# Moving the side work of a fused deformable convolution and expert layer to other slots of its software pipeline

## The edit

The amount of computation, the tiles and the rings are the same. What moves:

- FETCH, 0 and RESULT of a block stay where they are to each other, but SUMMED goes from 2 to 4 steps and STORED from 3 to 5; a chunk's blocks begin 4 steps later, and the first iteration of its joins is figured anew. The last join is in iteration 48 where it was 49.
- Ranking's results and spreading become a stage R of their own, 10 groups behind. GpSimd spreads one row set after each of the gathers 13 to 20 (before: two after each of the gathers 32 to 35), fills ends after 21 and 22, and collects after 21, 23, ... 35 (before: 4, 6, ... 18).
- ScalarE computes first corners 3 pairs ahead (before: 2).
- The second part of the join, on TensorE, ScalarE and SyncE, goes to the next iteration (stage W, pairs 1, 3, 5 and the store at 7; before: 13 to 17).
- VectorE, TensorE and ScalarE get new pairs for most side work.
- The scratch tile more shares the memory of shifts.

```diff
-LAG_P, LAG_X, LAG_B, LAG_M = 2, 7, 8, 9
+LAG_P, LAG_X, LAG_B, LAG_M, LAG_R = 2, 7, 8, 9, 10
+LEAD = 3
...
-        ready = (FIRST[c] + n - 1 + LAG_M + 1) * PAIRS + 8
+        ready = (FIRST[c] + n - 1 + LAG_R) * PAIRS + 12
...
-        done = (step + 8) // PAIRS + 1
+        done = (step + PAIRS - 1) // PAIRS
...
-FETCH, RESULT, SUMMED, STORED = -2, 1, 2, 3
+FETCH, RESULT, SUMMED, STORED = -2, 1, 4, 5
...
+        more = shifts[:].rearrange("p q k t e -> p (q k t e)")[:, 0:E * KMOST].rearrange("p (e k) -> p e k", e=E)
...
-            return dict(on, O=i in JOINS)
+            return dict(on, O=i in JOINS, W=i - 1 in JOINS)
...
-                    if j == 17 and on["O"]:
-                        o = JOINS.index(i)
+                    if j == 7 and on["W"]:
+                        o = JOINS.index(i - 1)
                         sp.wait_ge(s_o, CC * o + CC)
                         sp.dma_start(out[o], outT[:]).then_inc(s_out, 16)
...
-                    if 7 <= s < 7 + ZROWS // ZDMAS and chunk_over:
-                        fill_ends(s - 7)
-                    if 4 <= s < 4 + 2 * SLOTS and s % 2 == 0 and on["O"]:
-                        collect((s - 4) // 2)
-                    if s == 11 and on["M"]:
+                    if 13 <= s < 13 + SLOTS and on["R"]:
+                        spread(s - 13)
+                    if s == 17 and on["M"]:
                         rsqrt_tiles()
-                    if s == 21 and on["A"]:
+                    if s == 19 and on["A"]:
                         rsqrt_channels()
-                    if s >= SAMP - SLOTS // 2 and on["M"]:
-                        for k in range(TOP):
-                            spread(TOP * (s - SAMP + SLOTS // 2) + k)
+                    if 21 <= s < 21 + ZROWS // ZDMAS and chunk_over:
+                        fill_ends(s - 21)
+                    if 21 <= s < 21 + 2 * SLOTS and s % 2 and on["O"]:
+                        collect((s - 21) // 2)
...
                 if g == 0:
-                    first_corner(0)
-                    first_corner(1)
+                    for pair in range(LEAD):
+                        first_corner(pair)
...
-                        if PAIRS * g + j + 2 < PAIRS * groups:
-                            first_corner(PAIRS * g + j + 2)
-                    if j == 11 and on["M"]:
+                        if PAIRS * g + j + LEAD < PAIRS * groups:
+                            first_corner(PAIRS * g + j + LEAD)
+                    if j == 16 and on["M"]:
...
-                    if j in (15, 17) and on["O"]:
-                        o, cc = JOINS.index(i), (j - 15) // 2
+                    if j in (3, 5) and on["W"]:
+                        o, cc = JOINS.index(i - 1), (j - 3) // 2
...
-                    if j == 8 and on["M"]:
+                    if j == 1 and on["R"]:
+                        between = place_tokens()
+                    if j == 2 and on["R"] and ends_chunk(r):
+                        between = list_blocks()
+                    if j == 9 and on["P"]:
+                        between = place_samples()
+                    if j == 12 and on["P"]:
+                        between = place_weights()
+                    if j == 13 and on["M"]:
                         between = top2()
-                    if j == 12 and on["M"]:
-                        between = place_tokens()
-                    if j == 13 and on["P"]:
-                        between = place_samples()
-                    if j == 14 and on["P"]:
-                        between = place_weights()
-                    if j == 15 and on["M"] and ends_chunk(m):
-                        between = list_blocks()
                     if on["B"]:
                         blend(j, between)
-                    if j in (10, 12, 13, 14, 17) or not on["B"]:
+                    if j in (1, 5, 10, 12, 15) or not on["B"]:
                         for _ in between:
                             pass
...
-                    if j == 1 and on["M"]:
+                    if j == 3 and on["M"]:
                         finish_tile(TILES - 1, m)
-                    if j == 4 and on["M"]:
+                    if j == 7 and on["M"]:
                         norm_tiles()
-                    if on["B"] and j in (8, 11, 16):
-                        finish_tile((8, 11, 16).index(j), g)
+                    if on["B"] and j in (8, 12, 17):
+                        finish_tile((8, 12, 17).index(j), g)
-                    if j == 6 and on["A"]:
+                    if j == 4 and on["A"]:
                         channel_stats()
-                    if j in (3, 5, 7, 10) and on["O"]:
-                        mix_tile((3, 5, 7, 10).index(j))
+                    if j in (10, 12, 14, 16) and on["O"]:
+                        mix_tile((j - 10) // 2)
-                    if j == 11 and on["P"]:
+                    if j == 8 and on["P"]:
                         for _ in take_offsets():
                             pass
```

More of the change, by code:

```diff
@@ L326, in build @@
         N_PAD = 4 + (FILLS if images > 1 else 0)
-        last = max(JOINS[-1], (BEGINS[-1] + STORED) // PAIRS) + 1
+        last = max(JOINS[-1] + 1, (BEGINS[-1] + STORED) // PAIRS) + 1
         assert LAG_X - LAG_P + 1 == FILLS
@@ L333, in active @@
             on = {s: 0 <= i - lag < groups
-                  for s, lag in (("A", 0), ("P", LAG_P), ("X", LAG_X), ("B", LAG_B), ("M", LAG_M))}
-            return dict(on, O=i in JOINS)
+                  for s, lag in (("A", 0), ("P", LAG_P), ("X", LAG_X), ("B", LAG_B), ("M", LAG_M), ("R", LAG_R))}
+            return dict(on, O=i in JOINS, W=i - 1 in JOINS)
         def iterate(body):
@@ L479, in body @@
             def body(i, on):
-                a, x, g, m = i, i - LAG_X, i - LAG_B, i - LAG_M
+                a, g, m, r = i, i - LAG_B, i - LAG_M, i - LAG_R
                 def rsqrt_tiles():
@@ L496, in spread @@
                 def spread(k):
-                    pool.wait_ge(s_slot, m + 1)
+                    pool.wait_ge(s_slot, r + 1)
                     choice, t = k // TILES, k % TILES
                     nc.gpsimd.indirect_dma_start(
-                        z_rows, bass.IndirectOffsetOnAxis(slot[:, m, choice, t:t + 1], 0),
-                        z[:, m % 2, t], None).then_inc(s_scat[m % 2], 16)
+                        z_rows, bass.IndirectOffsetOnAxis(slot[:, r, choice, t:t + 1], 0),
+                        z[:, r % 2, t], None).then_inc(s_scat[r % 2], 16)
                 def fill_ends(n):
-                    pool.wait_ge(s_zidx, chunk_of(m - 1) + 1)
+                    pool.wait_ge(s_zidx, chunk_of(r) + 1)
                     nc.gpsimd.indirect_dma_start(
@@ L523, in collect @@
                         bass.IndirectOffsetOnAxis(yslot[:, o, choice, t:t + 1], 0)).then_inc(s_ygot[t], 16)
-                chunk_over = 0 < m <= groups and ends_chunk(m - 1)
+                chunk_over = on["R"] and ends_chunk(r)
                 if not on["B"]:
@@ L530, in body @@
                         rsqrt_tiles()
+                    if on["R"]:
+                        for k in range(SLOTS):
+                            spread(k)
                     if chunk_over:
@@ L536, in body @@
                             collect(k)
-                    if on["M"]:
-                        for k in range(SLOTS):
-                            spread(k)
                     return
@@ L655, in body @@
                                        (ps_m if on["B"] else ps_conv[q])[:]).then_inc(s_a_raw, 1)
-                    if j in (5, 6) and on["M"]:
-                        cc = j - 5
+                    if j in (8, 9) and on["M"]:
+                        cc = j - 8
                         act.wait_ge(s_zt_t, CC * m + cc + 1)
@@ L660, in body @@
                         nc.scalar.copy(zT[:, cc], ps_n[:]).then_inc(s_zt, 1)
-                    if j == 9 and on["P"]:
+                    if j == 3 and on["P"]:
                         act.wait_ge(s_p_conv, p + 1)
@@ L667, in body @@
                         nc.scalar.copy(shifted[64:96, :, 0:HW - 1], ps[64:96, :, 1:HW]).then_inc(s_p_shift, 1)
-                    for q in range(2) if on["A"] and j == 11 and not on["B"] else (j - 12,) \
-                            if on["A"] and j in (12, 13) and on["B"] else ():
+                    for q in range(2) if on["A"] and j == 10 and not on["B"] else (j - 10,) \
+                            if on["A"] and j in (10, 11) and on["B"] else ():
                         act.wait_ge(s_a_back, 2 * a + q + 1)
@@ L688, in body @@
                             "p (c w) -> p c w", c=CC), 0.0).then_inc(s_a_rows, 1)
-                    if j == 14 and on["O"]:
-                        o = JOINS.index(i)
+                    if j == 1 and on["W"]:
+                        o = JOINS.index(i - 1)
                         act.wait_ge(s_ct_t, o + 1)
@@ L827, in place_tokens @@
                 def place_tokens():
[L828 to L832, removed]
+                    then = chain(s_top, TOPS, r, 16)
```

(65 more changed lines are left out.)

11 lines of the change are left out of this document (2 added, 9 removed).

## The program it belongs to

```python
xn = ln_c(x)                                   # normalized over the 256 channels
pout = conv2d(xn, p_weight) + p_bias           # 3x3, 27 outputs: 9 dy, 9 dx, 9 masks
py, px = base + k + offset                     # a sampling point for each pixel and tap
sampled = bilinear(xn, py, px) * sigmoid(mask) # 4 corners, zero outside the image
x = x + einsum('bckhw,ock->bohw', sampled, w) + bias
t = tokens(x)                                  # 16384 tokens of 256
z = ln_t(t)
rw, re = top_k(softmax(z @ router_w.T), 2)     # 2 of 8 experts, weights made to sum to 1
for e in range(8):
    y = gelu(z @ w1[e] + b1[e]) @ w2[e] + b2[e]
    out = out + combine[:, e:e + 1] * y        # out starts from z; the result is t + out
```

## The kernel as it stood

| | before |
|---|---|
| median of 3 runs | 3370.51 us (3359.28 to 3382.37) |
| profiled execution | 3364.07 us, span 3362.1 us |
| TensorE busy, share of the span | 2677.6 us, 80% |
| VectorE busy | 2156.5 us, 64% |
| GpSimd busy | 1903.2 us, 57% |
| ScalarE busy | 1510.3 us, 45% |
| DMA | 876.55 MB, mean 261 GB/s |
| mean granted TensorE clock | 0.917 |

### Its profile

How to read it: one execution, slowest core, us unless ns; L and a number is a source line. 1 busy time by engine, 2 the same in 40 slices (tenths; PEclk the granted TensorE clock), 3 DMA queues, 4 the chain that set the end, 5 groups by cost and what they waited for, 6 DMA issues and landing times.

```text
span 3362.1 us, 54102 instructions
## 1 busy us (share of the span) xinstructions
PE 2677.6 (80%) x14164; PEld 2156.0 (64%) x14164; DVE 2156.5 (64%) x6795; ACT 1510.3 (45%) x3547; POOL 1903.2 (57%) x1842
## 2 busy tenths in 40 slices
PE   3587778887888878887888878888788888878776
PEld 1265557765667766775677667766677776766662
DVE  2487776677666676668676676667666666665322
ACT  1344445543445544554444444544454444444441
POOL 1177775557555465656655576555655666654315
PEclk8799999999999999999999999999999898988995
DMA  6688887878887788887877787877877887775433
GB/s 208 196 324 292 288 297 263 295 262 299 281 280 243 268 292 281 281 289 271 288 266 244 273 305 266 282 270 266 282 268 263 286 289 273 270 254 199 136 108 127
DMA packets 348341, 876.55 MB, mean 261 GB/s; under 512 B 45888, under 2 KB 162632, under 8 KB 347916
## 3 DMA queue, kind: packets, MB, share of 16 engines
q0 software_dynamic: 193664, 684.44, 58.7%
q1 hardware_dynamic: 154380, 188.67, 17.1%
HBM read 723.90 MB, written 149.04 MB: 260 GB/s over the span
## 4 chain that ended last, share of the span: by engine, by line
PE 55%; DVE 11%; DMA 10%; POOL 8%; issue 8%; ACT 3%; ACTq 1%; SPq 0%; DVEq 0%; POOLq 0%
PE ps_conv L1047 20%; PE ps_y L1087 8%; PE ps_f L1067 8%; DVE samp L735 8%; DMA patch<-patch_table,idx_ring 7%; PE ps_t L1023 6%; POOL patch L548 5%; PE ps_m L1146 3%; DMA xa<-xg 3%; POOL z_rows L500 2%; PE ps_n L1195 2%; PE ps_n L1131 2%; ACT zinT L609 1%; PE ps_f L1058 1%; PE ps_n L1192 1%
## 5 line engine op out<-in xcount | busy, mean ns | idle before, releaser
L548 POOL DMA_INDIRECT patch<-patch_table,idx_ring x1152 | 1210.0, 1050 | 988.1 <-DVE samp L735 697.9
L735 DVE SCALAR_TENSOR_TENSOR samp<-patch,w_ring,samp 128x256 f32<-128x256 f32 x3456 | 1495.6, 477 | 148.2 <-ACT samp L581 144.7
L1047 PE MATMUL ps_conv<-convw,sampT 128*128 128x256 f32 x4608 | 1186.5, 402 | 2.4 <-ACT sampT L588 2.4
L1047 PEld LDWEIGHTS ps_conv<-convw,sampT 128*128 128x128 f32 x4608 | 885.2, 204 | 127.5 <-issue 16.8
L581 ACT ACTIVATE samp<-patch,w_ring 128x256 f32<-128x256 f32 x1152 | 543.9, 512 | 353.9 <-DMA patch<-patch_table,idx_ring 320.5
L588 ACT COPY sampT<-ps_t 128x512 f32<-128x512 f32 x576 | 338.9, 588 | 535.0 <-PE ps_t L1023 532.2
L1023 PE MATMUL ps_t<-ident,samp 128*128 128x128 f32 x2304 | 379.3, 290 | 248.4 <-DVE samp L735 248.4
L766 DVE SCALAR_TENSOR_TENSOR yout<-zin,ps_y 128x256 f32<-128x256 f32 x326 | 155.9, 478 | 626.7 <-PE ps_y L1087 626.4
L1023 PEld LDWEIGHTS ps_t<-ident,samp 128*128 128x128 f32 x2304 | 279.1, 148 | 352.6 <-DVE samp L735 298.2
L1067 PE MATMUL ps_f<-zinT,w1e 128*128 128x128 f32 x2408 | 351.4, 291 | 168.7 <-ACT zinT L609 167.5
L1067 PEld LDWEIGHTS ps_f<-zinT,w1e 128*128 128x128 f32 x2408 | 318.4, 200 | 220.1 <-ACT zinT L609 211.0
(11 more groups left out here) (147 smaller groups left out, 2108.6 us busy)
## 6 DMA issues: line engine op xcount, KB each, us to landing
zin<-z_rows SPq DMA_DIRECT2D x326, 136.0 KB, 4.8
y_rows<-yout SPq DMA_DIRECT2D x326, 128.0 KB
patch_table<-xt SPq DMA_DIRECT2D x96, 256.0 KB
patch<-patch_table,idx_ring POOLq DMA_INDIRECT x1152, 6.0
xa<-xg SPq DMA_DIRECT2D x32, 512.0 KB, 6.7
xb<-xg SPq DMA_DIRECT2D x32, 512.0 KB, 5.5
out<-outT SPq DMA_DIRECT2D x32, 512.0 KB
patch_table<-zeros SPq DMA_DIRECT2D x6, 1430.0 KB
```

The lines of the kernel that those rows point to most:

```text
L548: nc.gpsimd.indirect_dma_start(patch[:, n % GRING], None, table, bass.IndirectOffsetOnAxis(idx_ring[:, g % RING, s:s + 1], 0)).then_inc(s_ ...
L735: ins = nc.vector.scalar_tensor_tensor(samp[:, n % SRING], src, w_ring[:, g % RING, c, s:s + 1], samp[:, n % SRING], ALU.mult, ALU.add)
L1047: ins = nc.tensor.matmul(dst, sampT[:, j % TRING, h, cc], convw[:, k, cc], start=False, stop=(k == TAPS - 1 and cc == CC - 1), skip_group_ ...
```

## Expected

TensorE was taken to bound the kernel. Input wait 45 and sample wait 100 us made 145, scaled to 180, kept at 140; with 11 at the end, 3370 - 140 - 11 gave about 3220 us, range 3130 to 3330.

## On the chip

The kernel now needs 5.2% less time.

The changed kernel takes 3189.32 us, the median of 4 runs (3185.98 to 3200.21), against 3364.9 us for the kernel before in the same comparison: a ratio of 0.9477, 95% interval 0.9431 to 0.9523, so 5.2% less. The profiled execution has a span of 3186.9 us at a mean granted clock of 0.936 (0.917 before).

A forecast was written before the change was run, and what follows sets the result against it.

The forecast's parts named there:

- The bound: Steady part: TensorE bounds the kernel, busy 500.8 of 600 us, its three largest waits 355 us from 600 to 3000.
- The input wait: TensorE's 53.5 us wait for xa, fetched behind SyncE's store of outT; storing at pair 7 takes 45 us off.
- The sample wait: TensorE's 154.8 us wait for blended samples, laid to bunched work and VectorE following closely; two thirds, 100 us, goes.
- three things together: Sums three steps behind, one spread to a gather, first corners three pairs ahead: whole six-sample ring used, 100 us off.
- Bunched operations on VectorE: Blends, placement and eight row spreads meet in the last pairs; named as part of the sample wait, no separate size.
- The end: Behind the last block one join fewer stands; joins are 10.7 us apart, so 11 us off.
- The DMA engines as a brake: Steady part: DMA engines already 0.81 busy, a faster pace lengthens each gather; so 140 us kept of 180.
- The forecast way to a slower time: GpSimd's interleaved spreads and collects empty the gather ring: 3 us in 32 groups, 3466 us; slower by over 1%: 0.05.

## Looking back

### Why the time was in the range, and what was wrong on the way to it

The main cause of the gain is the distance at which VectorE's side work reads what TensorE made. In the kernel before, VectorE read logits, ranks and offsets one pair behind TensorE; the change makes it three. In a version of the changed kernel with ScalarE's first corners and the blocks' sums put back to where they were before, the time was 3083.2 us; when three TensorE parts were then moved so that VectorE read logits, offsets and ranks 1, 1 and 2 pairs behind, and nothing else changed, it was 3255.7 us, 172 us more. From 600 to 2800 us TensorE's wait for blended samples went from 59.1 to 157.4 us, and VectorE's waits for logits and offsets from none to 120.7 and 64.3 us.

TensorE's timelines tell in which pair those waits for samples stand (us from 600 to 2800, times):

| version | all | in the pair right behind the ranks | right behind the logits |
|---|---|---|---|
| the kernel before: ranks and logits read 1 pair behind | 143.7 | 69.4 (24) | 7.9 (3) |
| 3083.2 us: both read 3 behind | 59.1 | none | 4.7 (4) |
| 3255.7 us: ranks read 2 behind, logits 1 | 157.4 | none | 63.5 (24) |
| the changed kernel: both read 3 behind | 17.4 | none | none |

So nearly half of the wait before came once in each group, behind the one read of the ranks, though VectorE waited only 47.0 us for them (34.0 for ranks, 13.0 for counts); with the logits one pair behind and the ranks two, such a wait came behind the logits instead. VectorE's waits for logits, for ranks and the counts made with them, and for offsets in the kernel before, from 600 to 3000 us:

```profile
DVE lg L801 <- PE ps_n L1131: 126.0, 25, 7.0
...
DVE rank L836 <- PE ps_n L1162: 36.4, 18, 2.9
DVE cnt L834 <- PE ps_n L1162: 15.4, 8, 2.4
...
DVE po L926 <- PE ps_m L1154: 4.1, 6, 0.9
```

One place of the ranks in the kernel before looks like this (start us, us, what, [idle before <- released by]):

```profile
1620.11 0.48 DVE L735 SCALAR_TENSOR_TENSOR samp<-patch,w_ring,samp 128x256 f32<-128x256 f32 x1
...
1621.99 0.39 PE L1162 MATMUL ps_n<-hots,moe 128*128 128x32 f32 x2
1622.42 0.19 DVE L836 SCALAR_TENSOR_TENSOR rank<-moe,ps_n 128x32 f32<-128x32 f32 x1 [1.83 <-PE ps_n L1162]
1622.52 0.48 DVE L735 SCALAR_TENSOR_TENSOR samp<-patch,w_ring,samp 128x256 f32<-128x256 f32 x1
...
1625.25 0.66 PE L1023 MATMUL ps_t<-ident,samp 128*128 128x128 f32 x4 [2.87 <-DVE samp L735]
```

The mechanism is that two engines wait in turns. Ranks and logits are read between the first and the second of a pair's six blends. In the kernel before, TensorE makes the ranks as the last thing of pair 11 and needs the samples of pair 12 right after, while VectorE can't go on with the blends of pair 12 until the ranks are there. Its logits, in pair 7, had half of the offset convolution behind them (2.65 us in one chain), and that work of TensorE's own may be why they cost it less; in the version of 3255.7 us they are the last thing of pair 12. In the version of 3255.7 us one such turn was longer: VectorE stood 9.08 us before the copy of the logits, with the next blend of the pair behind it in its list; TensorE was late with them because of a wait of its own, and then waited 2.65 us for the held-back blends. The Trainium skill, in "TensorE: Matmul & The Clock Gate" under "Architectural detail: the array is 16× 32×32, not 1× 128×128", calls the queues of ScalarE and VectorE strict FIFOs; the blend held for 9.08 us agrees with that.

The 172 us are more than the 98 us that the wait for samples grew by. Scaled to the same number of matmuls from 600 to 2800 us, the version of 3255.7 us has about 93 us more idle time of TensorE and about 66 us more busy time (estimates from 10446 matmuls in 1895.4 us busy against 11202 in 1966.3); its granted clock there was 0.94 against 0.98. By pairs, the wait for samples grew by 62 us in pair 13, right behind the logits, by 20 in pair 9, right behind VectorE's read of the offsets, and by 25 in pair 11, in five waits with no cause shown; in the other pairs it fell by 9.

The 209.2 us that the stretch from first to last blend won can be laid out along the versions, by one profiled execution of each: 62.4 with the store of the output moved alone, 72.4 from there to the version of 3255.7 us, 163.4 from that to 3083.2 us, and 89.0 lost again by the later sums and the longer lead. The distance is the largest step. It is not an exact copy of what the change undid: VectorE waited 4.1 us for offsets in the kernel before and 64.3 in the version of 3255.7 us, the ranks were one pair behind before and two there, and the logits had less behind them on TensorE.

Point by point:

- **The bound.** The forecast put TensorE as what bounds the steady part, with its waits as what could be won. That held: the stretch from first to last blend fell from 2930.7 to 2721.5 us, and TensorE did 6.5% more matmuls in 600 us.
- **The input wait, 45 us forecast.** This held, with 10 us more than forecast. The kernel before fetched the next group's input in SyncE's list behind the store of an output that comes late. With that store alone moved to the next iteration the time was 3315.2 us against 3370.3, 55 us less, and TensorE's wait for the input was gone.
- **The sample wait, 100 us forecast.** The wait did vanish, from 143.7 to 17.4 us between 600 and 2800, but the step that gave the reasons is the one that failed. The wait was put down to bunched work in the last pairs and to VectorE following TensorE closely at the block results, and what was to remove it were three things together: later sums, spreads one to a gather, and first corners three pairs ahead. None of the three brings the gain in time. Spreads one to a gather, added to the moved store, made 3308.6 from 3315.2 us, within the uncertainty, with the wait for samples at 166.9 us against 161.8. First corners 3 ahead and sums at 4 together cost 106 us (3189.3 with them, 3083.2 without), although the longer lead does shorten the wait for samples, from 59.1 to 15.8 us with the sum at 2. Closeness was the right kind of cause, put on the wrong read: VectorE's wait for a block's result is mostly harmless, and the version of 3083.2 us has 402.7 us of it from 600 to 2800. Passed over were VectorE's reads of logits, ranks and offsets, the first two of them in the middle of its blends. Its waits for them in the kernel before, 126.0 us for logits, 51.8 for ranks and counts and 4.1 for offsets from 600 to 3000 us, are all smaller than the 459.3 us for block results; the costliest to TensorE was that for ranks and counts, with 69.4 us of waiting for samples right behind it.
- **Bunched operations on VectorE.** Also named as a reason, and not borne out. With the placement in fewer pairs at the distances of the change the time was 3081.0 us against 3083.2. In the kernel before, where samples and weights are placed in pairs 13 and 14, TensorE waited 2.0 us for samples in these two pairs, and 17.0 us in pairs 16 and 17, whose gathers the row spreads follow. Another 43.5 us stood in pairs 1 to 7 and have no cause shown. How much the placing of tokens adds to the 69.4 us behind the ranks, in the same pair, is not separated.
- **The other two of the three things had to fit each other.** With all slots as changed, five combinations of lead and sum were timed; of these, a lead of 2 with the sum at 2 and one of 3 with the sum at 3 are best:

| first corners ahead | sum at 2 | sum at 3 | sum at 4 |
|---|---|---|---|
| 2 | 3083.2 us | not run | 3849.7 us |
| 3 | 3188.9 us | 3090.6 us | 3189.3 us, the change |

  With the lead beyond the sum, ScalarE waits longer for patches in front of copies that TensorE needs (372.5 us from 600 to 2800 against 168.9 with a lead of 2, both with the sum at 2). With the sum beyond the lead, TensorE waits for the single bank of block results (65.0 us in the changed kernel, 356.3 us from 600 to 2900 with a lead of 2). These waits show where time went; they don't add up to the differences of 106 and 660 us.
- **The end, 11 us forecast for one join fewer.** The part from the last blend on went from 270.4 to 266.0 us, so 4 us were won there in all. The blocks of the last chunk also begin 4 steps later, which the forecast did not set against it.
- **The start, not forecast.** It lost 38 us: the first blend comes at 199.4 us where it was 161.0. In the iterations without gathers the change takes the offsets ahead of normalizing the input, so the normalization waits for a convolution that has nothing to do with it. With that order put back in the version of 3083.2 us, the first blend came at 160.6 us and the time fell by 35.5 us, to 3047.7.
- **The DMA engines as a brake.** Forty microseconds were held back because they were 0.81 busy. They went to 0.87, and to 0.90 in the fastest stretches of the version of 3083.2 us, while the median gather landed in 6.3 us after 6.0. No run here shows this brake as a cost.

The sum came near the measured time by luck in part: a cause worth 172 us was missed, and so were losses of 106 us (lead and sum) and 38 us (start) that pull the other way. The forecast way to a slower time, GpSimd's interleaved issues letting the gather ring run dry, did not come true.

Not shown: how the 172 us of time divide among logits, offsets and ranks; what the 72.4 us come from, with the later slots of the collects and of the join's second half among the candidates; and what the distance is worth at the lead of 3 and the sum at 4 that the change has. In the changed kernel VectorE still waited 66.4 us for logits and 39.7 for ranks from 600 to 2900 us, three pairs behind by its list, with no wait of TensorE for samples right behind either.

### What to carry to other kernels

When two engines that walk one software pipeline feed each other both ways, place every read of the other engine's side results some stages behind the write, above all a read that stands in front of work which the other engine needs next. Judge a wait by that and not by its total: here 402.7 us of VectorE's waiting for block results stood in one of the fastest versions, and 47.0 us of waiting for ranks and their counts (34.0 and 13.0, from 600 to 2800 us) had 69.4 us of TensorE's waiting for samples behind them. Lead and lag of a pair of stages that share a bank or a ring are one setting, so change them together and time neighbouring values. Look at the filling of the pipeline by itself after a reordering, since an order that suits the steady part can put an unneeded wait into each iteration of the start.

### What the runs showed that was not expected

- One step of a constant moved the time by up to 660 us: a lead of 2 in place of 3 with the sum at 4 gave 3849.7 us, slower than the kernel before all changes, while the same lead with the sum at 2 gave 3083.2 us.
- The granted clock of TensorE was by and large higher in the faster versions. Its mean over the profiled execution was 0.876 in the kernel of 3849.7 us, 0.915 in that of 3255.7, 0.936 after, 0.940 in that of 3083.2 and 0.943 in that of 3047.7. It is no strict order: with first corners 3 ahead and the sum at 2 it was 0.924 at 3188.9 us, as long as the changed kernel took at 0.936.
- GpSimd can issue a spread behind each of eight gathers, or two behind each of four, with no difference that these runs can tell (3308.6 and 3315.2 us), with a ring of 8 patches in both.
